# The first routed expert's weights, split inside the attention's last super tile

### Which function is being tuned?

```python
xn = _layernorm(x)
x = x + attention(xn) + ffn(xn)

def ffn(x):
    gates = _route(flat_x, Wr)
    out = jnp.zeros_like(flat_x)
    for e in range(NUM_EXPERTS):
        h = jax.nn.silu(flat_x @ W1[e].T) * (flat_x @ W3[e].T)
        out = out + gates[:, e:e + 1] * (h @ W2[e].T)
    return out
```

### What does the change do?

The block behind the loop goes, and its work is called from the loop as `first(j)`, one j for each of 18 steps, starting with the second step of the last super tile. It is cut into four copies and four subtractions for w1 and w3 and two of each for w2, twelve pieces of 1024 columns. The semaphore counts of the next block are raised by eight to match.

```diff
+                    def first(j):
+
+                        if j == 0:
+                            g.wait_ge(m["proj_ps"], NPC * NS)
+                            g.wait_ge(m["s_ps"], HV * SUP * (NS - 1))
+                            g.wait_ge(m["xt_out"], 16)
+                            for q in range(4):
+                                g.wait_ge(sc_out[q], 16 * (NT // 4))
+                            for a_, w_ in enumerate((w1v, w3v)):
+                                G.dma_start(first13[:, :, a_, :], w_[0]).then_inc(m["stage0"], 16)
+                        if j == 9:
+                            g.wait_ge(m["st_done"], 4)
+                            G.dma_start(first2[:], w2v[0]).then_inc(m["stage0"], 16)
+                        if 5 <= j < 13:
+                            k_, a_, lo = (j - 5) // 4, (j - 5) // 2 % 2, (j - 5) % 2
+                            hi_ = w13h[:, 0, k_, a_, :]
+                            if lo:
+                                g.wait_ge(m["st_done"], j - 5)
+                                G.tensor_tensor(w13l[:, 0, k_, a_, :], first13[:, k_, a_, :], hi_.bitcast(F32), ALU.subtract).then_inc(m["st_done"], 1)
+                            else:
+                                g.wait_ge(m["stage0"], 32)
+                                G.tensor_copy(hi_, first13[:, k_, a_, :]).then_inc(m["st_done"], 1)
+                        if 14 <= j < 18:
+                            c_, lo = 4 * ((j - 14) // 2), (j - 14) % 2
+                            hi_ = w2h[:, 0, c_:c_ + 4, :]
+                            if lo:
+                                g.wait_ge(m["st_done"], j - 6)
+                                G.tensor_tensor(w2l[:, 0, c_:c_ + 4, :], first2[:, c_:c_ + 4, :], hi_.bitcast(F32), ALU.subtract).then_inc(
+                                    m["st_done" if j < 17 else "w_split"], 1)
+                            else:
+                                g.wait_ge(m["stage0"], 48)
+                                G.tensor_copy(hi_, first2[:, c_:c_ + 4, :]).then_inc(m["st_done"], 1)
+
                     for k in range(1, NT * UN + 1):
                         scale(k - 1)
+                        if F0 <= k < F0 + 18:
+                            first(k - F0)
...
-                    g.wait_ge(m["proj_ps"], NPC * NS)
-                    g.wait_ge(m["xt_out"], 16)
-                    w1v, w3v, w2v = by_rows(w1_t), by_rows(w3_t), by_rows(w2_t)
-                    for a_, w_ in enumerate((w1v, w3v)):
-                        G.dma_start(first13[:, :, a_, :], w_[0]).then_inc(m["stage0"], 16)
-                    g.wait_ge(m["stage0"], 32)
-                    G.tensor_copy(w13h[:, 0], first13[:]).then_inc(m["st_done"], 1)
-                    g.wait_ge(m["st_done"], 1)
-                    G.tensor_tensor(w13l[:, 0], first13[:], w13h[:, 0].bitcast(F32), ALU.subtract).then_inc(m["st_done"], 1)
-                    g.wait_ge(m["st_done"], 2)
-                    G.dma_start(first2[:], w2v[0]).then_inc(m["stage0"], 16)
-                    g.wait_ge(m["stage0"], 48)
-                    G.tensor_copy(w2h[:, 0], first2[:]).then_inc(m["st_done"], 1)
-                    g.wait_ge(m["st_done"], 3)
-                    G.tensor_tensor(w2l[:, 0], first2[:], w2h[:, 0].bitcast(F32), ALU.subtract).then_inc(m["w_split"], 1)
                     g.wait_ge(m["w_split"], 1)
```

More of the change, by code:

```diff
@@ L448, in scatter @@
                             G.indirect_dma_start(xg_rows, bass.IndirectOffsetOnAxis(slot[:, t:t + 1], 0), tl[t % 4], None).then_inc(sc_out[t % 4], 16)
+                    w1v, w3v, w2v = by_rows(w1_t), by_rows(w3_t), by_rows(w2_t)
+                    F0 = NU * (NS - 1) + 1
+                    def first(j):
[29 more added lines that the diff above has]
+                                G.tensor_copy(hi_, first2[:, c_:c_ + 4, :]).then_inc(m["st_done"], 1)
@@ L1146, in _ @@
                         G.tensor_copy(w2h[:, b], st2[:]).then_inc(m["st_done"], 1)
-                        g.wait_ge(m["st_done"], 4 * e + 1)
+                        g.wait_ge(m["st_done"], 4 * e + 9)
                         G.tensor_tensor(w13l[:, b], st13[:], w13h[:, b].bitcast(F32), ALU.subtract).then_inc(m["st_done"], 1)
                         G.tensor_tensor(w2l[:, b], st2[:], w2h[:, b].bitcast(F32), ALU.subtract).then_inc(m["st_done"], 1)
-                        g.wait_ge(m["st_done"], 4 * e + 3)
+                        g.wait_ge(m["st_done"], 4 * e + 11)
                         G.memset(gtick1[:], 0.0).then_inc(m["w_split"], 1)
```

### What does the profiler show before the change?

One profiled execution on the slowest core, in us unless ns is written; L12 is line 12 of the kernel. 1 busy time (PEld: TensorE's weight loads), 2 busy tenths in 40 slices (PEclk: granted clock), 3 DMA queues, 4 the chain that ended last, 5 costly groups with the idle time before them and its releaser, 6 DMA issues. The chain is left out here.

```text
span 1263.5 us, 25837 instructions
## 1 busy us (share of the span) xinstructions
PE 1194.1 (95%) x8452; PEld 985.1 (78%) x8453; DVE 682.9 (54%) x2302; ACT 586.9 (46%) x1751; POOL 511.7 (40%) x388
## 2 busy tenths in 40 slices
PE   5998999999999999997199999999999899999998
PEld 5966777777777777775188898898888788888887
DVE  6578777777777777674033333333334344444444
ACT  3355777686877777785022222222222233333332
POOL 7033787545454545455560550633632111111110
PEclk9978999999999999999599999999999999999999
DMA  8560323000000000001232303223220111111110
GB/s 250 200 178 7 84 90 85 14 10 2 10 2 10 2 10 2 16 2 67 97 118 93 125 29 129 75 78 129 88 69 17 42 51 51 50 50 50 50 33 17
DMA packets 81221, 78.37 MB, mean 62 GB/s; under 512 B 37744, under 2 KB 70640, under 8 KB 80880
## 3 DMA queue, kind: packets, MB, share of 16 engines
q1 hardware_dynamic: 67312, 39.54, 10.9%
q0 software_dynamic: 9600, 33.56, 7.7%
q10 hardware_dynamic: 4224, 4.19, 1.0%
HBM read 48.51 MB, written 26.74 MB: 60 GB/s over the span
## 5 line engine op out<-in xcount | busy, mean ns | idle before, releaser
L436 POOL TENSOR_TENSOR prob<-prob,fs 128x768 f32<-128x768 f32 (+1 forms) x120 | 165.9, 1382 | 168.5 <-DVE fs L934 137.7
L905 DVE CUSTOM_DVE_ANT_0 wraw<-bank,mask 128x192 f32<-128x192 f32 x512 | 152.8, 354 | 92.0 <-PE bank L592 89.8
L1028 ACT ACTIVATE prob<-wraw,mx 128x192 f32<-128x192 f32 x384 | 170.0, 449 | 3.5 <-DVE mx L905 2.8
L1184 PE MATMUL bank<-weights,fxh 128*128 x608 | 168.0, 398 | 1.3 <-DVE fxl L1236 1.2
L1340 PE MATMUL bank<-exh,weights 128*128 128x512 f32 x512 | 159.1, 392 | 2.8 <-PEq L1072 2.8
L1003 ACT COPY xts<-bank 128x512 f32<-128x512 f32 x160 | 93.7, 586 | 124.8 <-PE bank L612 111.6
L1184 PEld LDWEIGHTS bank<-weights,fxh 128*128 128x128 f32 x608 | 112.4, 190 | 23.3 <-issue 1.9
L1322 POOL DMA_INDIRECT gat<-yg_rows,slot x32 | 30.4, 949 | 242.8 <-DVE acc L1402 203.0
L1241 DVE TENSOR_TENSOR hs<-sl,bank 128x512 f32<-128x512 f32 x76 | 52.3, 688 | 136.7 <-ACT sl L1108 136.6
L1203 PE MATMUL bank<-weights,hth 128*128 x608 | 112.1, 285 | 2.2 <-DVE htl L1248 2.2
L1340 PEld LDWEIGHTS bank<-exh,weights 128*128 128x128 f32 x512 | 96.3, 189 | 22.8 <-issue 3.0
(11 more groups left out here) (236 smaller groups left out, 2764.6 us busy)
## 6 DMA issues: line engine op xcount, KB each, us to landing
st<-in_w_t POOLq DMA_DIRECT2D x21, 1024.0 KB, 8.0
xg_rows<-zrow SPq DMA_DIRECT2D x1, 4864.0 KB, 17.1
xin<-xg_rows SPq DMA_DIRECT2D x38, 128.0 KB, 2.0
yg_rows<-ysb SPq DMA_DIRECT2D x38, 128.0 KB, 1.7
acc<-in_x SPq DMA_DIRECT2D x8, 512.0 KB, 5.2
xn_rows<-xn_t ACTq DMA_DIRECT2D x8, 512.0 KB, 3.7
xn_cols<-xnt SPq DMA_DIRECT2D x1, 4096.0 KB, 11.9
xn_t<-xn_rows SPq DMA_DIRECT2D x32, 128.0 KB, 2.1
```

What stands on the lines that cost most here:

```text
L436: G.tensor_tensor(pv_, pv_, f_.rearrange("p (h o) -> p h o", o=1).broadcast_to([P, h_, n_]), ALU.mult).then_inc(m["p_sc"], 1)
L905: ins = V.tensor_tensor_reduce(sub[k % 2][:, c, :], bank[(h + q) % 3][:, KW * o:KW * o + KW], mask[:, 0 if (it is None and t == 0) else 1, ...
L1028: ins = A.activation(prob[k % 4][:, c, :], sub[k % 2][:, c, :], ACT.Exp, scale=-1.0, bias=mx[k % 2][:, c:c + 1], accum_out=sm[k % 4][:, c: ...
L1184: last_ = T.matmul(bank[2 * q + ab][:], st_[:, k, :], wt[:, bass.ds(par, 1), k, ab, 512 * q:512 * q + 512].rearrange("p o f -> p (o f)"), ...
```

### How fast was the old version?

| what | value |
|---|---|
| time, median of 3 runs | 1265.67 us (1263.97 to 1266.13) |
| profiled execution, its own time | 1265.27 us |
| span of its trace | 1263.5 us |
| TensorE busy | 1194.1 us (95%) |
| VectorE busy | 682.9 us (54%) |
| ScalarE busy | 586.9 us (46%) |
| GpSimd busy | 511.7 us (40%) |

### What did the forecast say?

The prediction took GpSimd alone to set the end where the change acts: 28.0 us of tail less 4.5 for a longer attention, plus 1 for the clock, gives 1265.67 - 24.5, about 1241 us, 8 times in 10 between 1236 and 1247.

### Faster or slower?

Run time went down by 1.8%.

The kernel after takes 1242.36 us (median of 4 runs, 1241.4 to 1242.93) against 1265.03 us before (1263.97 to 1266.13). The ratio is 0.982 with a 95% interval of 0.9803 to 0.9837, so it is 22.7 us faster. The span of the profiled execution fell from 1263.5 to 1239.9 us.

A forecast was written before the change was run, and what follows sets the result against it.

The forecast's parts named there:

- The attention would end 4 to 5 us later: Last super tile: pieces between GpSimd's scalings cause about 6 us of lag, partly absorbed by TensorE; attention ends 4 to 5 us later.
- about 6 us of lag: GpSimd's queue in the last super tile: six copy-subtract pairs each lacking about 0.9 us, plus the third load's issue.
- The gap of 3.55 us between the blocks would stay: From GpSimd's last subtraction to TensorE's start of the experts: 3.55 us, claimed to stay.
- The first matmuls would run at a higher clock: TensorE at the experts' start: with a gap of about 4 us, up to 2 us faster; 1 us taken.
- The expert loop would only move earlier: Behind the experts' start: the loop only moves earlier, since loads for expert 2 start with its block as before.
- The way to the other side: Last super tile: pieces run two to three times longer, TensorE starves, 28 us given back, near 1269 us; slower had chance 0.03.
- The main term: Between attention and experts: GpSimd's load and split of expert 1's weights leaves the path, up to 28.0 us.

### Why was the prediction right, and where steps of it missed?

**The main cause.** GpSimd's load and split of expert 1's weights stood alone behind the attention and held the experts back for 28.0 us, from 592.71 to 620.75 in the kernel before. Inside the attention's last super tile they run while the other engines work, and the experts start at 601.65 instead of 624.30. With the twelve copies and subtractions left out altogether, the time fell by 29.7 us, so 22.7 of about 30 us were had. With the loads of w1 and w3 alone moved inside and all arithmetic left behind the attention, the experts started 11.8 us earlier, about half of the way; hiding the arithmetic brought the other half, net of its price. The prediction gave this term 28.0 us, and that step held: in the kernel after, GpSimd is done at 593.61, ahead of the attention's end at 600.73.

**The attention would end 4 to 5 us later: it was 8.0, and this step missed.** The prediction counted GpSimd's queue alone: pieces that don't fit into 1.2 us of idle time delay the scalings behind them. That part is real, but it was mis-sized. With VectorE's product made of single columns, which takes the second cause away, the last super tile was 3.58 us longer than before, and GpSimd's last scaling ended 3.37 us later, where the prediction had about 6 us of lag. It also let TensorE absorb some 2 us of the lag; none was absorbed, as at the end TensorE reads at once what GpSimd has scaled (in the kernel before the last scaling ends at 587.31 and the transposes start at 587.36). What the prediction left out is VectorE. The product of sums and gates has two inputs in SBUF. Beside a GpSimd that hardly pauses, it took up to 2.71 us instead of 0.15, and what stands behind it in VectorE's order waited too: the reciprocal, for which GpSimd's next scaling then paused, and an addition that TensorE needs. With single columns the super tile was 4.67 us shorter than in the kernel after, and the products took 0.57 us each time. GpSimd's last scaling accounts for 3.16 of the 4.67 us: it ended 54.06 us behind the start of the first, and 57.22 in the kernel after.

The Trainium skill states this, on the page "SBUF — State Buffer", section "Who interferes with whom": "A DVE instruction with two SBUF inputs contends with a GpSimd instruction that reads SBUF". The trace agrees, with 734 ns instead of 154 for the mean product. By the Trainium skill, the same page, section "Summary: rules for kernel authors", the second to issue waits until the first finishes. For most of the held products the trace agrees: one ended at 555.61, with GpSimd's subtraction at 555.59, and two others at 586.05 and 588.47, with scalings that ended at 586.04 and 588.44. One product waited longer: begun at 568.82, it was not let in at 569.53, where GpSimd's running subtraction ended, but at 571.50, behind a scaling and a copy that followed without a pause. The same product was held as long, 2.73 us, in a kernel that differs from the kernel after only by one addition of a single element at GpSimd's end. Why this one was passed over is not known.

A part of the 4.67 us is TensorE's granted clock. It fell to half twice in the last super tile of the kernel after, each time behind a stretch in which TensorE mostly waited. From the transposes of the last unit but one to the end of the last addition it is 8.50 us there (592.23 to 600.73), and 6.97 us at full clock in the kernel with single columns (589.32 to 596.29). So the second fall cost 1.53 us. With single columns neither fall came in the execution that was traced. The first fall does not belong to the held product every time: in that other kernel, whose attention is the same, the product was held as long, the clock stayed at full behind it, and the super tile was 1.06 us shorter. So the held product and the clock together cost 3.6 to 4.7 us in these traces. The run times fit but do not show it by themselves: the kernel with single columns was 26.3 us faster than before, the kernel after 22.7, on two chips, and two of the five runs with single columns took as long as the kernel after.

**The gap of 3.55 us between the blocks would stay: it shrank to 0.92, and this step missed too.** The prediction took it for the price of a block change. It is the price of a block change that GpSimd reaches last; behind VectorE it was 0.92. With one addition of a single element behind everything on GpSimd, and no other change, it was 3.38 us again, and the kernel was only 20.2 us faster than before.

**The first matmuls would run at a higher clock, 1 us: right in size.** TensorE's second transpose of rows comes 8.66 us behind the first (601.65 to 610.31), and came 9.43 us behind it (624.30 to 633.73): 0.8 us. The clock was at full for the first transposes (0.41 us for the pair instead of 0.66) but fell to half soon after all the same: 0.50 in the stretches from 603 to 606, where the kernel before had 0.50 from the start to 630.

**The expert loop would only move earlier: held.** From its first transpose to the end of the span it is 638.25 us against 639.20.

**The way to the other side, pieces two to three times longer beside a busy VectorE: it did not come.** The copies and subtractions take 1.04 and 2.36 us in the loop, and 1.04 and 2.34 us behind it beside an idle VectorE. Cutting itself costs 1.6 us, 6 x (1.04 + 2.36) = 20.4 against 18.8 us in four pieces; the prediction had put the pieces at the old 18.7 us.

The forecast of 1241 us came so close to 1242.36 by luck, because the two misses nearly cancel: 3.5 us too little for the longer attention and 2.6 us too much for the gap. The main term, the tail of 28.0 us, was not luck.

### What carries over to other kernels?

Work that fills an engine's idle time is priced in two steps: its own queue (does each piece fit into the idle time, and how much lag does the reader absorb), and the instructions of other engines that need what it holds. Before GpSimd is filled up beside VectorE, look for VectorE instructions with two SBUF inputs on the path; one of four columns cost 3.6 to 4.7 us here, with the clock that followed, and in another form it was not held. And see which engine ends a block last: the same block change cost 0.9 us behind VectorE and 3.4 behind GpSimd.

### What was not expected of the hardware?

- A product of four columns with two SBUF inputs was held for 2.71 us, and for 2.73 in another kernel with the same attention, across three GpSimd instructions in a row; other products were let in between two GpSimd instructions that followed without a pause (at 586.05 and 588.47). Single columns with a scalar from a pointer took 0.57 us for four beside a GpSimd that was busy for all of 30 us.
- TensorE's granted clock fell to half in the middle of the attention, for some 3.4 us, behind stretches in which it was busy for 0.43 and 0.23 us of 1 us each. In the same attention of another kernel it stayed at full behind stretches of 0.66 and 0.26.
- The change of blocks behind GpSimd's last instruction took 3.38 us with only one element added, against 0.92 us behind VectorE's.
